# A part of the slope updates of a recurrence moved from VectorE to GpSimd

## The chip, the cores and the metric

The kernel runs on one core of one Trainium2 chip. The core has TensorE (PE in the profile), VectorE (DVE), ScalarE (ACT), GpSimd (POOL) and the SyncE queue (SP), which issues DMAs. The metric is the device time of one execution in microseconds.

## The reference

The reference is two transformer layers on 4 sequences of 512 tokens with width 128: causal attention with 16 heads, a mixture of 8 experts, then a layer with a memory matrix, and a second mixture. Each is followed by a layer norm. Only the third part matters here:

```python
def step(M, kv):
    k_t, v_t = kv
    v_pred = jnp.einsum('bf,bfd->bd', k_t, M)
    surprise = jnp.linalg.norm(v_t - v_pred, axis=-1, keepdims=True)
    delta = k_t[:, :, None] * v_t[:, None, :]
    M = M + eta_c[None, :, None] * surprise[:, :, None] * delta
    return (_ln2(M), None)
M, _ = jax.lax.scan(step, M0, (kT, vT))
```

`_ln2` takes the mean of the matrix away and divides by its standard deviation. The 512 steps follow each other: the surprise of a step depends on the memory that the step before left.

## The kernel before, in words

The 512 steps are cut into 32 chunks (`NCH`) of 16 steps (`CH`). Inside a chunk the matrix is not updated. The kernel instead keeps, for each of the 4 sequences on one partition each, a row `level` of 38 numbers (`NR`): for each step of the chunk a linear term and a squared term of its surprise, and the variance and the scale behind them. A step with index t does this:

- `clamp(t)` on VectorE computes `y` and `step_w` from `level` and `tau`, the scale.
- ScalarE takes a square root, which gives `w`, the weight of the step, and announces it with the semaphore `w_made`.
- `add_square(t)` on VectorE computes `partial` from `level` and the square of the weight.
- `add_linear(t)` on VectorE computes the new `level` from `partial`, `w` and row t of `slope`. ScalarE computes the next `tau` at the same time.
- `turn_slopes(t)` on VectorE corrects the rows of `slope` that belong to later steps: row r, for every r above t, gets `w` times a table `now` added, in the columns 2t+3, 2t+5, ... up to 37. That is (15 - t) rows of (18 - t) elements on 4 partitions.
- `carry_eps(t)` updates two numbers of `level`. Then the next step begins with `clamp(t + 1)`.

Row r of `slope` is first read by `add_linear(r)`. The table `slope` of a chunk is a DMA's copy of a constant table, into which VectorE and ScalarE copy sums that TensorE made: rows 0 to 3 by VectorE (announced by `scan_chain`), rows 4 to 15 by ScalarE (`lin_kept`), and three columns of all rows by VectorE (`slope_ready`). `turn_slopes(0)` waits for `lin_kept`. Both `slope` and `now` are there twice, and a chunk c uses the copy `half` = c % 2.

VectorE's instructions stand in the order of the code: all of a step before the next step. Every `scalar_tensor_tensor` goes through the helper `stt`, which is line L1212 for all of them, and every `tensor_tensor` through `tt`, L1209. They are told apart by the names of their tiles. GpSimd does the scaling of the attention's probabilities (L477), some powers and copies before the recurrence, and two products of tables (L509). In its program the next instruction behind those products (L512) waits for the end of the recurrence.

Of the kernel before, what the change touches and what calls it, by code (L numbers as in the profile page):

```python
# [5 lines left out]
def seq_postln_kernel(nc, ins, out, scratch):  # L6
# [60 lines left out]
    with ExitStack() as ctx:  # L67
# [57 lines left out]
        with ExitStack() as A:  # L125
# [87 lines left out]
            token_gate = k_flat[:, 192:192 + 6 * ST].rearrange("p (k t) -> p k t", k=2)  # L213
            be1_rows = q_exp[0:EX, :]
            before = k_exp[:, :, :].rearrange("p a f -> p (a f)")[:, 0:P]
            zero_rows, ones_p = (gm_rows[:, :, :].rearrange("p a f -> p (a f)")[:, n * P:(n + 1) * P] for n in range(2))
# [31 lines left out]
            sem, "logits_done logits_kept shifted gate_exp gate_made".split())  # L248
        mem_loaded, k_low, k_exped, kv_kept, q_done, q_kept, T_staged, gram_done, gram_kept = map(
            sem, "mem_loaded k_low k_exped kv_kept q_done q_kept T_staged gram_done gram_kept".split())  # L250
        rms_T, k_done, v_done, v_kept, k_made, kT_done, kT_kept, vT_done, vT_kept, q_low, q_exped = map(
            sem, "rms_T k_done v_done v_kept k_made kT_done kT_kept vT_done vT_kept q_low q_exped".split())
        rows_sent, gram_sent, consts_ready, tab_chain, tab_pool, eta_set = map(
# [4 lines left out]
            sem, "kv_prods_done products_done spread_made lin_done lin_kept scan_chain y_made w_made T_made tau_made".split())  # L258
        partial_made, slope_ready, rescaled, rho_made, rho_out, rho_kept, mem_scaled, wT_done, wT_kept = map(
            sem, "partial_made slope_ready rescaled rho_made rho_out rho_kept mem_scaled wT_done wT_kept".split())  # L260
        w_rows_made, mem_added, mem_set, root_made, ggT_done, ggT_kept, cross_done, cross_kept, xw_made = map(
# [6 lines left out]
            sem, "var2_made rstd2_made normed2 x2_T x2_stored late_weights vw_done vw_kept".split())  # L268
        memT_done, memT_kept, mw_done, mw_kept, mo_done, mo_kept = map(
            sem, "memT_done memT_kept mw_done mw_kept mo_done mo_kept".split())  # L270
        d_loaded, h1_done, h1_kept, gateT_done, gateT_kept, be_done, be_kept, stored, rms_var, rms_normed = map(
# [43 lines left out]
        def flat(ap):  # L315
            return ap.rearrange("p a d -> p (a d)")
# [152 lines left out]
        def _(pool):  # L469
# [88 lines left out]
        def _(pe):  # L558
# [203 lines left out]
            for c in range(NCH):  # L762
# [20 lines left out]
                if c == NCH - 1:  # L783
                    for b in range(B):
                        m = pe.matmul(banks[6][0:b32, b * D:(b + 1) * D], vT_all[:, c, b, :], woutT[:, :], start=True, stop=True)
                    m.then_inc(vw_done, 1)
                    pe.wait_ge(mem_scaled, c)
                    pe.wait_ge(lin_kept, c)
                    for b in range(B):
                        m = pe.transpose(banks[5][:, b * F:(b + 1) * F], mem[:, b, :], ident[0:F, 0:F])  # L790
                    m.then_inc(memT_done, 1)
                    pe.wait_ge(memT_kept, 1)
                    for b in range(B):
                        pe.matmul(banks[4][0:F, b * D:(b + 1) * D], memT[:, b, :], woutT[:, :], start=(b == 0), stop=False)
# [271 lines left out]
        def _(dve):  # L1066
# [78 lines left out]
            def memory_inputs(b, at):  # L1145
# [30 lines left out]
                if at == 4:  # L1176
                    dve.wait_ge(k_done, b + 1)
                    dve.tensor_scalar(flat(k_exp[:, :, :]), banks[5][:, 0:ST * F], 0.0, None, ALU.min).then_inc(k_low, 1)
                    dve.wait_ge(q_done, b + 1)
                    dve.tensor_scalar(q_exp[:, :], banks[4][0:F, :], 0.0, None, ALU.min).then_inc(q_low, 1)  # L1180
                if at == 5:
                    dve.wait_ge(k_exped, b + 1)
                    dve.wait_ge(kT_done, b)
                    stt(flat(k_rows[:, :, :]), banks[5][:, 0:ST * F], 0.0, flat(k_exp[:, :, :]), ALU.max, ALU.add).then_inc(k_made, 1)
                    dve.wait_ge(q_exped, b + 1)
                    stt(qT[:, b * S:(b + 1) * S], banks[4][0:F, :], 0.0, q_exp[:, :], ALU.max, ALU.add).then_inc(q_kept, 1)
                    dve.wait_ge(k_made, b + 1)
# [188 lines left out]
            for c in range(NCH):  # L1376
# [35 lines left out]
                def turn_slopes(u):  # L1412
                    s = slope[:, half, u + 1:CH, 2 * u + 3:NR:2]
                    j0, nt, nu = Z_TILES[u // GROUP]
                    first = Z_AT[u // GROUP] + (u - j0) * nt * nu
                    z = now[0:B, half, first:first + nt * nu].rearrange("p (t u) -> p t u", t=nt)[:, u + 1 - j0:nt, u - j0:nu]
                    counted(stt(s, z, w[:, 0, u:u + 1], s, ALU.mult, ALU.add))
# [296 lines left out]
        def _(act):  # L1714
# [37 lines left out]
            def memory_inputs(b, at):  # L1752
# [8 lines left out]
                if at == 5:  # L1761
                    act.wait_ge(k_low, b + 1)
                    act.activation(k_exp[:, :, :], k_exp[:, :, :], ACT.Exp).then_inc(k_exped, 1)
                    act.wait_ge(q_low, b + 1)
                    act.activation(q_exp[:, :], q_exp[:, :], ACT.Exp).then_inc(q_exped, 1)
# [50 lines left out]
            for c in range(NCH):  # L1816
# [18 lines left out]
                for t in range(CH):  # L1835
# [32 lines left out]
                    if t == 7 + B and c == NCH - 1:  # L1868
                        act.wait_ge(memT_done, 1)
                        act.activation(flat(memT[:, :, :]), banks[5][:, 0:B * F], ACT.Copy).then_inc(memT_kept, 1)  # L1870
                    if t == 6 + B and c < NCH - 1:
# [163 lines left out]
```

## Time and profile before

| | us |
|---|---|
| median of 3 runs | 1596.53 |
| lowest and highest of them | 1595.54 and 1596.73 |
| the profiled execution | 1595.52 |
| its span | 1593.5 |
| VectorE busy in the span | 1070.0 |
| GpSimd busy in the span | 355.4 |

The span is the time from the first to the last instruction in the trace, and 2.0 us of the profiled execution lie around it. Busy times of engines overlap each other, so they do not add up to the span.

### The profile page before, as it was taken

What the parts mean: (1) busy time and instruction counts of PE and PEld (TensorE: products, weight loads), DVE (VectorE), ACT (ScalarE), POOL (GpSimd) and SP (SyncE); (2) the same over time, 40 slices, a digit from 0 to 9 for tenths busy, and PEclk for the clock granted to TensorE, in tenths of its full rate; (3) what the DMA queues carried; (4) which work ended last, traced back from release to release, by engine and by line L of the source; (5) the groups of instructions that cost most, each with busy time, mean ns of one, the idle gap of its engine ahead of it and who ended that gap; (6) DMA issues with size and microseconds to landing.
All of it is one profiled execution on the core that took longest, in us unless ns stands there. A gap on an engine that the chain in (4) does not pass through costs nothing.

```text
span 1593.5 us, 28505 instructions
## 1 busy us (share of the span) xinstructions
PE 1132.1 (71%) x8460; PEld 797.1 (50%) x8460; DVE 1070.0 (67%) x5316; ACT 836.2 (52%) x2596; POOL 355.4 (22%) x358
## 2 busy tenths in 40 slices
PE   7999999999989951555655565556555654897666
PEld 3665666656667741333433343334333433586554
DVE  3555555556365448888889988998898888442224
ACT  3655655555523431666566656665666566334332
POOL 4675766766420010000000000000000000122104
PEclk9999999999999985555555555555555555799998
DMA  4000000000001133300000000000000000012111
GB/s 167 2 1 1 1 1 2 1 2 1 7 1 37 37 71 98 118 8 7 8 7 8 7 9 7 7 7 9 7 7 8 9 7 3 1 44 80 32 32 47
DMA packets 50377, 36.20 MB, mean 23 GB/s; under 512 B 26784, under 2 KB 46120, under 8 KB 49456
## 3 DMA queue, kind: packets, MB, share of 16 engines
q1 hardware_dynamic: 47728, 30.92, 6.8%
q0 software_dynamic: 1536, 3.15, 0.6%
q8 instruction: 69, 1.13, 0.3%
q14 instruction: 84, 0.69, 0.1%
q10 hardware_dynamic: 960, 0.31, 0.1%
HBM read 18.91 MB, written 13.97 MB: 21 GB/s over the span
## 4 chain that ended last, share of the span: by engine, by line
DVE 43%; PE 10%; issue 4%; POOL 2%; ACT 2%; DMA 1%; DVEq 1%; SPq 1%; POOLq 0%; ACTq 0%
DVE level L1212 12%; DVE partial L1212 8%; DVE slope L1212 7%; DVE step_w L1212 4%; DVE y L1212 4%; PE bank L999 2%; PE bank L1014 2%; PE bank L849 2%; PE bank L840 1%; PE bank L959 1%; POOL now L532 1%; POOL scratch_slots L525 1%; ACT tau L1845 1%; DVE tR L1611 1%; PE bank L970 1%
## 5 line engine op out<-in xcount | busy, mean ns | idle before, releaser
L477 POOL TENSOR_SCALAR probs<-probs,row_stats 128x512 f32<-128x512 f32 (+3 forms) x256 | 273.5, 1083 | 142.9 <-DVE row_stats L1225 142.8
L1837 ACT ACTIVATE w<-level,y 4x2 f32<-4x2 f32 x512 | 151.7, 296 | 210.6 <-DVE y L1212 189.6
L1722 ACT ACTIVATE probs<-masked,row_stats 128x512 f32<-128x512 f32 (+3 forms) x256 | 141.6, 554 | 166.1 <-DVE row_stats L1118 165.3
L1845 ACT ACTIVATE tau<-w,partial,slope 4x1 f32<-4x1 f32 x480 | 185.0, 386 | 80.1 <-DVE partial L1212 38.3
L512 POOL TENSOR_TENSOR rho<-level,neg_half 4x1 f32<-4x1 f32 x1 | 0.5, 538 | 752.2 <-DVE level L1490 752.2
L1212 DVE SCALAR_TENSOR_TENSOR slope<-now,w,slope 4x270 f32<-4x270 f32 (+14 forms) x480 | 150.1, 313 | 11.3 <-ACT slope L1852 10.7
L814 PE MATMUL bank<-kg_all,mem 64*128 64x32 f32 x248 | 59.2, 400 | 123.6 <-ACT mem L1825 123.6
L1212 DVE SCALAR_TENSOR_TENSOR level<-slope,w,partial 4x36 f32<-4x36 f32 (+15 forms) x512 | 117.1, 229 | 24.4 <-DVE partial L1212 2.2
L1212 DVE SCALAR_TENSOR_TENSOR partial<-now,step_w,level 4x36 f32<-4x36 f32 (+15 forms) x512 | 116.8, 228 | 17.1
L1118 DVE CUSTOM_DVE_ANT_0 masked<-bank,mask 128x512 f32<-128x512 f32 (+3 forms) x256 | 114.9, 486 | 7.6 <-PE bank L587 6.5
L814 PEld LDWEIGHTS bank<-kg_all,mem 64*128 64x128 f32 x248 | 55.1, 324 | 126.8 <-ACT mem L1825 126.8
L587 PE MATMUL bank<-qk_pair 64*128 64x256 f32 (+3 forms) x512 | 105.6, 489 | 13.2 <-DVE row_stats L1118 12.3
L1212 DVE SCALAR_TENSOR_TENSOR level<-now,level 4x2 f32<-4x2 f32 (+1 forms) x514 | 104.4, 203 | 3.9 <-DMA lin_tab<-scratch_r 3.8
L614 PE MATMUL bank<-probsT,v_pair 128*64 128x128 f32 x1280 | 98.4, 283 | 0.0
L600 PE MATMUL bank<-ident,probs 128*128 128x128 f32 x640 | 96.7, 281 | 0.8 <-POOL probs L477 0.8
L1212 DVE SCALAR_TENSOR_TENSOR y<-level,tau 4x1 f32<-4x1 f32 x481 | 96.7, 201 | 0.0
L1212 DVE SCALAR_TENSOR_TENSOR step_w<-level,tau 4x1 f32<-4x1 f32 x481 | 96.5, 201 | 0.0
L1111 DVE COPY qk_pair<-bank 128x512 f32<-128x512 f32 x64 | 43.8, 684 | 78.2 <-PE bank L574 78.2
L614 PEld LDWEIGHTS bank<-probsT,v_pair 128*64 128x64 f32 x1280 | 67.3, 136 | 55.2 <-issue 26.6
L1133 DVE SCALAR_TENSOR_TENSOR x_rows<-bank,gate,x_rows 128x128 f32<-128x128 f32 x128 | 36.0, 344 | 69.5 <-PE bank L661 66.6
L1940 ACT ACTIVATE gram<-bank,k_rows 128x128 f32<-128x128 f32 x152 | 43.3, 370 | 74.5 <-PE bank L999 74.4
L600 PEld LDWEIGHTS bank<-ident,probs 128*128 128x128 f32 x640 | 69.6, 141 | 18.2 <-issue 12.1
(311 smaller groups left out, 2440.3 us busy)
## 6 DMA issues: line engine op xcount, KB each, us to landing
scratch_gram<-gram SPq DMA_DIRECT2D x3, 768.0 KB, 4.0
weights<-in_W SPq DMA_DIRECT2D x2, 1024.0 KB, 12.9
weights<-in_we SPq DMA_DIRECT2D x1, 2048.0 KB, 8.4
spare<-in_we SPq DMA_DIRECT2D x1, 2048.0 KB, 13.0
scratch_y<-vT_all SPq DMA_DIRECT2D x8, 256.0 KB, 2.3
scratch_slots<-gm_rows SPq DMA_DIRECT2D x1, 1472.0 KB
now<-tab SPq DMA_DIRECT2D x32, 45.2 KB
now<-scratch_slots SPq DMA_DIRECT2D x5, 256.0 KB, 4.1
```

Of the source, the lines that this page charges most:

```text
L477: pool.tensor_scalar(probs[:, i % SLOTS, hh, 0:W], probs[:, i % SLOTS, hh, 0:W], row_stats[:, i % 8, hh, 2:3], None, ALU.mult).then_inc(pr ...
L587: pe.matmul(s_bank[(2 * i + hh) % 3][:, 0:(qt + 1) * P], qk_pair[rows, n % 2, 0, qt * P:(qt + 1) * P], qk_pair[rows, n % 2, 1, 0:(qt + 1) ...
L600: t = pe.transpose(t_bank[use % 2][:, at + k * P:at + (k + 1) * P], probs[:, i % SLOTS, hh, k * P:(k + 1) * P], ident[:, :])
L614: m = pe.matmul(pv_bank[hh * E_DIM:(hh + 1) * E_DIM, qt * P:(qt + 1) * P], v_pair[:, n % 3, k, hh * E_DIM:(hh + 1) * E_DIM], probsT[:, n % ...
L814: m = pe.matmul(banks[0][:, b * b32:(b + 1) * b32], mem[:, b, :], kg_all[:, c + 1, b, :], start=True, stop=True)
L1111: dve.tensor_copy(dst, proj_bank[:, :]).then_inc(proj_kept, 1)
L1118: dve.tensor_tensor_reduce(out=masked[:, i % 2, hh, 0:W], in0=s_bank[u % 3][:, 0:W], in1=mask[:, S - W:S], scale=-0.125, scalar=3.0e38, op ...
L1212: return dve.scalar_tensor_tensor(out=out, in0=a, scalar=scalar, in1=c, op0=op0, op1=op1)
L1722: act.activation(probs[:, i % SLOTS, hh, 0:W], masked[:, i % 2, hh, 0:W], ACT.Exp, bias=row_stats[:, i % 8, hh, 0:1], scale=-1.0, accum_ou ...
L1837: act.activation(w[:, :, t:t + 1], level[:, 2 * t + 1:2 * t + 2].unsqueeze(1).to_broadcast([B, 2, 1]), ACT.Sqrt, bias=y[:, t:t + 1], scale ...
L1845: act.activation(tau[:, t + 1:t + 2], w[:, 0, t:t + 1], ACT.Sqrt, bias=partial[:, new:new + 1], scale=slope[:, half, t, new:new + 1]).then ...
L1940: s = act.activation(hid_ring[:, n % 3, ft * P:(ft + 1) * P], banks[n % 3][:, ft * P:(ft + 1) * P], ACT.Silu, bias=slot_bias[:, g, ft, j:j ...
```

## The change

In each chunk GpSimd now turns rows 10 to 15 of `slope` (`FAR_ROW` = 10) in steps 0 to 4 (`FAR_STEPS` = 5). Each turn is two instructions there: a `tensor_scalar` that writes `now` times `w` into a new small tile `far_part` (a part of the tile `k_exp`, by which name the rows show it), and a `tensor_tensor` that adds it to `slope`. It waits for `w_made` of each step, for the tables of the chunk, and for `lin_kept`. In these steps VectorE's `turn_slopes` does the rows up to 9 alone. Its turn of step 5 does all rows again and waits for `far_turned`, that is for GpSimd's fifth addition. Some pairs of semaphores elsewhere become one, with the same waits at the same places.

```diff
+    FAR_ROW, FAR_STEPS = 10, 5
...
+            far_part = k_exp[0:B, :, :].rearrange("p a f -> p (a f)")[:, P:P + (CH - FAR_ROW) * (CH + 2)].rearrange(
+                "p (t u) -> p t u", u=CH + 2)
...
+        def turns_of(half, u):
+
+            j0, nt, nu = Z_TILES[u // GROUP]
+            first = Z_AT[u // GROUP] + (u - j0) * nt * nu - j0 * nu
+            return now[0:B, half, first:first + (nt + j0) * nu].rearrange("p (t u) -> p t u", t=nt + j0)[:, :, u - j0:nu]
...
+            for c in range(NCH):
+                half, n0 = c % 2, c * CH
+                pool.wait_ge(tab_in[half], landed(c))
+                pool.wait_ge(slope_ready, c + 1)
+                for u in range(FAR_STEPS):
+                    s = slope[:, half, FAR_ROW:CH, 2 * u + 3:NR:2]
+                    part = far_part[:, :, 0:NU - 1 - u]
+                    pool.wait_ge(w_made, n0 + u + 1)
+                    if u == 0 and c >= 1:
+                        pool.wait_ge(lin_kept, c)
+                    pool.tensor_scalar(part, turns_of(half, u)[:, FAR_ROW:CH, :], w[:, 0, u:u + 1], None, ALU.mult).then_inc(far_part_made, 1)
+                    pool.wait_ge(far_part_made, c * FAR_STEPS + u + 1)
+                    pool.tensor_tensor(s, s, part, ALU.add).then_inc(far_turned, 1)
+                    pool.wait_ge(far_turned, c * FAR_STEPS + u + 1)
             pool.wait_ge(rescaled, NCH)
...
                 def turn_slopes(u):
-                    s = slope[:, half, u + 1:CH, 2 * u + 3:NR:2]
-                    j0, nt, nu = Z_TILES[u // GROUP]
-                    first = Z_AT[u // GROUP] + (u - j0) * nt * nu
-                    z = now[0:B, half, first:first + nt * nu].rearrange("p (t u) -> p t u", t=nt)[:, u + 1 - j0:nt, u - j0:nu]
+                    end = FAR_ROW if u < FAR_STEPS else CH
+                    if u == FAR_STEPS:
+                        dve.wait_ge(far_turned, FAR_STEPS * (c + 1))
+                    s = slope[:, half, u + 1:end, 2 * u + 3:NR:2]
+                    z = turns_of(half, u)[:, u + 1:end, :]
                     counted(stt(s, z, w[:, 0, u:u + 1], s, ALU.mult, ALU.add))
```

On GpSimd's list before, the products of tables are followed at once by the power behind the recurrence:

```order
300 L505 MEMSET gm_rows 128x128 [waits tabs_in]
301 L506 MEMSET gm_rows 128x128
302 L509 TENSOR_TENSOR spare<-tM 128x256 x2
303 L512 TENSOR_TENSOR rho<-level,neg_half 4x1 [waits rescaled]
304 L516 TENSOR_TENSOR rstd<-var_eps,neg_half 128x4 [waits var2_made]
```

In the changed kernel ten instructions for each of the 32 chunks stand between L509 and L512. Here is where the second chunk's begin:

```order
313 L530 TENSOR_SCALAR k_exp<-now,w 4x108 [waits w_made,slope_ready,lin_kept,tab_in1,far_turned]
314 L532 TENSOR_TENSOR slope<-slope,k_exp 4x6x18 [waits far_part_made]
315 L530 TENSOR_SCALAR k_exp<-now,w 4x6x17 [waits w_made,far_turned]
316 L532 TENSOR_TENSOR slope<-slope,k_exp 4x6x17 [waits far_part_made]
317 L530 TENSOR_SCALAR k_exp<-now,w 4x6x16 [waits w_made,far_turned]
318 L532 TENSOR_TENSOR slope<-slope,k_exp 4x6x16 [waits far_part_made]
319 L530 TENSOR_SCALAR k_exp<-now,w 4x6x15 [waits w_made,far_turned]
320 L532 TENSOR_TENSOR slope<-slope,k_exp 4x6x15 [waits far_part_made]
321 L530 TENSOR_SCALAR k_exp<-now,w 4x6x14 [waits w_made,far_turned]
322 L532 TENSOR_TENSOR slope<-slope,k_exp 4x6x14 [waits far_part_made]
```

So the multiplications and additions follow each other strictly: each waits for the one before it through a semaphore.

On VectorE the second chunk's turns before are these, of steps 0, 4 and 5, each with the instruction ahead of it (`add_linear` of the step):

```order
1209 L1212 SCALAR_TENSOR_TENSOR level<-slope,w,partial 4x36 [waits scan_chain,w_made,partial_made,slope_ready]
1210 L1212 SCALAR_TENSOR_TENSOR slope<-now,w,slope 4x15x18 [waits lin_kept]
...
1234 L1212 SCALAR_TENSOR_TENSOR level<-slope,w,partial 4x28 [waits w_made,partial_made]
1235 L1212 SCALAR_TENSOR_TENSOR slope<-now,w,slope 4x11x14
...
1242 L1212 SCALAR_TENSOR_TENSOR level<-slope,w,partial 4x26 [waits w_made,partial_made]
1243 L1212 SCALAR_TENSOR_TENSOR slope<-now,w,slope 4x10x13
```

The same places in the changed kernel:

```order
1209 L1235 SCALAR_TENSOR_TENSOR level<-slope,w,partial 4x36 [waits scan_chain,w_made,partial_made,slope_ready]
1210 L1235 SCALAR_TENSOR_TENSOR slope<-now,w,slope 4x9x18 [waits lin_kept]
...
1234 L1235 SCALAR_TENSOR_TENSOR level<-slope,w,partial 4x28 [waits w_made,partial_made]
1235 L1235 SCALAR_TENSOR_TENSOR slope<-now,w,slope 4x5x14
...
1242 L1235 SCALAR_TENSOR_TENSOR level<-slope,w,partial 4x26 [waits w_made,partial_made]
1243 L1235 SCALAR_TENSOR_TENSOR slope<-now,w,slope 4x10x13 [waits far_turned]
```

No instruction of VectorE came or went; the turns of steps 0 to 4 are six rows shorter, and that of step 5 has a wait.

## Rows read from the trace of the kernel before

**Rows 1.** The page: busy time by engine, and the chain that ended last.

```profile
PE 1132.1 (71%) x8460; PEld 797.1 (50%) x8460; DVE 1070.0 (67%) x5316; ACT 836.2 (52%) x2596; POOL 355.4 (22%) x358
...
DVE level L1212 12%; DVE partial L1212 8%; DVE slope L1212 7%; DVE step_w L1212 4%; DVE y L1212 4%; PE bank L999 2%; PE bank L1014 2%; PE bank L849 2%; PE bank L840 1%; PE bank L959 1%; POOL now L532 1%; POOL scratch_slots L525 1%; ACT tau L1845 1%; DVE tR L1611 1%; PE bank L970 1%
```

**Rows 2.** Busy time in two stretches: one chunk's steps 0 to 4, and the recurrence.

```profile
core 0: us, PE busy (x) PEld busy (x) DVE busy (x) ACT busy (x) POOL busy (x), PEclk, DMA share, GB/s
650.60:657.30 6.70, 4.87 (x23) 2.77 (x22) 6.34 (x34) 3.35 (x11) 0.00 (x0) 0.50 0.06 11
...
640.00:1340.00 700.00, 395.68 (x3244) 273.88 (x3244) 626.43 (x3522) 433.70 (x1501) 0.00 (x0) 0.50 0.05 13
```

**Rows 3.** The rescaling that ends each chunk: count, first and last start.

```profile
L1490 DVE TENSOR_SCALAR level<-level,rho x32: 216/217/218, 645.9 to 1353.8; 4x2 f32<-4x2 f32 x32
```

**Rows 4.** Timeline of the second chunk: start, us, engine, instruction, idle before.

```profile
650.25 0.33 ACT L1852 ACTIVATE slope<-bank 4x192 f32<-4x192 f32 x1
650.61 0.49 DVE L1212 SCALAR_TENSOR_TENSOR slope<-now,w,slope 4x270 f32<-4x270 f32 x1 [0.35 <-ACT slope L1852]
...
651.80 0.39 ACT L1845 ACTIVATE tau<-w,partial,slope 4x1 f32<-4x1 f32 x1
...
651.97 0.45 DVE L1212 SCALAR_TENSOR_TENSOR slope<-now,w,slope 4x238 f32<-4x238 f32 x1
652.35 0.20 DVE L1212 SCALAR_TENSOR_TENSOR level<-now,level 4x2 f32<-4x2 f32 x1
652.48 0.20 DVE L1212 SCALAR_TENSOR_TENSOR y<-level,tau 4x1 f32<-4x1 f32 x1
...
652.84 0.24 DVE L1212 SCALAR_TENSOR_TENSOR partial<-now,step_w,level 4x32 f32<-4x32 f32 x1
...
653.12 0.24 DVE L1212 SCALAR_TENSOR_TENSOR level<-slope,w,partial 4x32 f32<-4x32 f32 x1
...
657.30 0.34 DVE L1212 SCALAR_TENSOR_TENSOR slope<-now,w,slope 4x130 f32<-4x130 f32 x1
```

**Rows 5.** The turns by shape in the recurrence: count, busy us, mean ns.

```profile
L1212 DVE SCALAR_TENSOR_TENSOR slope<-now,w,slope 4x270 f32<-4x270 f32 x26 | 12.7, 489 | 8.9 <-ACT slope L1852 8.9
...
L1212 DVE SCALAR_TENSOR_TENSOR slope<-now,w,slope 4x154 f32<-4x154 f32 x26 | 9.4, 361 | 0.0
...
L1212 DVE SCALAR_TENSOR_TENSOR slope<-now,w,slope 4x70 f32<-4x70 f32 x26 | 7.1, 274 | 0.0
```

**Rows 6.** GpSimd's instructions by shape: count, busy us, mean ns.

```profile
L477 POOL TENSOR_SCALAR probs<-probs,row_stats 128x512 f32<-128x512 f32 x64 | 99.4, 1564 | 49.4 <-DVE row_stats L1225 49.4
...
L477 POOL TENSOR_SCALAR probs<-probs,row_stats 128x128 f32<-128x128 f32 x64 | 37.8, 603 | 64.3 <-DVE row_stats L1225 64.3
...
L509 POOL TENSOR_TENSOR spare<-tM 128x256 f32<-128x256 f32 x2 | 1.5, 748 | 0.0
```

**Rows 7.** Timeline ahead of the recurrence, GpSimd's fills beside a VectorE instruction.

```profile
441.31 7.81 DVE L1252 TENSOR_SCALAR x_rows<-x_rows,mv,rstd 128x128 f32<-128x128 f32 x3
...
446.92 1.80 POOL L489 MEMSET vT_all<- 128x2048 f32 x1
448.78 0.13 POOL L491 MEMSET pick<- 128x1 f32 x1
```

**Rows 8.** That VectorE instruction over the span: ns least/median/most.

```profile
L1252 DVE TENSOR_SCALAR x_rows<-x_rows,mv,rstd x16: 327/342/7495, 136.8 to 449.0; 128x128 f32<-128x128 f32 x16
```

**Rows 9.** Timeline in the attention, GpSimd beside VectorE instructions with two inputs.

```profile
160.22 0.16 DVE L1225 RECIPROCAL row_stats<-row_stats 128x2 f32<-128x2 f32 x1
160.48 3.10 POOL L477 TENSOR_SCALAR probs<-probs,row_stats 128x512 f32<-128x512 f32 x2 [3.12 <-DVE row_stats L1225]
...
161.58 0.18 DVE L1094 TENSOR_TENSOR gate<-gate,either 128x32 f32<-128x32 f32 x1
...
162.23 0.53 DVE L1097 TENSOR_TENSOR gate<-gate,gate_sum 128x32 f32<-128x32 f32 x1
```

**Rows 10.** The last of them over the span: ns least/median/most.

```profile
L1097 DVE TENSOR_TENSOR gate<-gate,gate_sum x6: 191/388/525, 162.2 to 1439.3; 128x32 f32<-128x32 f32 x5, 128x96 f32<-128x96 f32 x1
```

More of the change, by code:

```diff
@@ L248, in seq_postln_kernel @@
             sem, "logits_done logits_kept shifted gate_exp gate_made".split())
[L249 to L252, printed above, removed]
+        mem_loaded, kq_low, kq_exped, kv_kept, q_done, q_kept, T_staged, gram_done, gram_kept = map(
+            sem, "mem_loaded kq_low kq_exped kv_kept q_done q_kept T_staged gram_done gram_kept".split())
+        rms_T, k_done, v_done, v_kept, k_made, kT_done, kT_kept, vT_done, vT_kept = map(
+            sem, "rms_T k_done v_done v_kept k_made kT_done kT_kept vT_done vT_kept".split())
         rows_sent, gram_sent, consts_ready, tab_chain, tab_pool, eta_set = map(
@@ L258, in seq_postln_kernel @@
             sem, "kv_prods_done products_done spread_made lin_done lin_kept scan_chain y_made w_made T_made tau_made".split())
-        partial_made, slope_ready, rescaled, rho_made, rho_out, rho_kept, mem_scaled, wT_done, wT_kept = map(
-            sem, "partial_made slope_ready rescaled rho_made rho_out rho_kept mem_scaled wT_done wT_kept".split())
+        partial_made, slope_ready, rescaled, far_turned, far_part_made, rho_made, rho_out, rho_kept, mem_scaled, wT_done, wT_kept = map(
+            sem, "partial_made slope_ready rescaled far_turned far_part_made rho_made rho_out rho_kept mem_scaled wT_done wT_kept".split())
         w_rows_made, mem_added, mem_set, root_made, ggT_done, ggT_kept, cross_done, cross_kept, xw_made = map(
@@ L268, in seq_postln_kernel @@
             sem, "var2_made rstd2_made normed2 x2_T x2_stored late_weights vw_done vw_kept".split())
-        memT_done, memT_kept, mw_done, mw_kept, mo_done, mo_kept = map(
-            sem, "memT_done memT_kept mw_done mw_kept mo_done mo_kept".split())
+        mw_done, mw_kept, mo_done, mo_kept = map(
+            sem, "mw_done mw_kept mo_done mo_kept".split())
         d_loaded, h1_done, h1_kept, gateT_done, gateT_kept, be_done, be_kept, stored, rms_var, rms_normed = map(
@@ L790, in _ @@
                         m = pe.transpose(banks[5][:, b * F:(b + 1) * F], mem[:, b, :], ident[0:F, 0:F])
-                    m.then_inc(memT_done, 1)
-                    pe.wait_ge(memT_kept, 1)
+                    m.then_inc(vw_done, 1)
+                    pe.wait_ge(vw_kept, 2)
                     for b in range(B):
@@ L1177, in memory_inputs @@
                     dve.wait_ge(k_done, b + 1)
-                    dve.tensor_scalar(flat(k_exp[:, :, :]), banks[5][:, 0:ST * F], 0.0, None, ALU.min).then_inc(k_low, 1)
+                    dve.tensor_scalar(flat(k_exp[:, :, :]), banks[5][:, 0:ST * F], 0.0, None, ALU.min).then_inc(kq_low, 1)
                     dve.wait_ge(q_done, b + 1)
-                    dve.tensor_scalar(q_exp[:, :], banks[4][0:F, :], 0.0, None, ALU.min).then_inc(q_low, 1)
+                    dve.tensor_scalar(q_exp[:, :], banks[4][0:F, :], 0.0, None, ALU.min).then_inc(kq_low, 1)
                 if at == 5:
-                    dve.wait_ge(k_exped, b + 1)
+                    dve.wait_ge(kq_exped, 2 * b + 1)
                     dve.wait_ge(kT_done, b)
                     stt(flat(k_rows[:, :, :]), banks[5][:, 0:ST * F], 0.0, flat(k_exp[:, :, :]), ALU.max, ALU.add).then_inc(k_made, 1)
-                    dve.wait_ge(q_exped, b + 1)
+                    dve.wait_ge(kq_exped, 2 * b + 2)
                     stt(qT[:, b * S:(b + 1) * S], banks[4][0:F, :], 0.0, q_exp[:, :], ALU.max, ALU.add).then_inc(q_kept, 1)
@@ L1761, in memory_inputs @@
                 if at == 5:
[L1762 to L1765, printed above, removed]
+                    act.wait_ge(kq_low, 2 * b + 1)
+                    act.activation(k_exp[:, :, :], k_exp[:, :, :], ACT.Exp).then_inc(kq_exped, 1)
+                    act.wait_ge(kq_low, 2 * b + 2)
+                    act.activation(q_exp[:, :], q_exp[:, :], ACT.Exp).then_inc(kq_exped, 1)
                     act.wait_ge(v_done, b + 1)
@@ L1868, in _ @@
                     if t == 7 + B and c == NCH - 1:
-                        act.wait_ge(memT_done, 1)
-                        act.activation(flat(memT[:, :, :]), banks[5][:, 0:B * F], ACT.Copy).then_inc(memT_kept, 1)
+                        act.wait_ge(vw_done, 2)
+                        act.activation(flat(memT[:, :, :]), banks[5][:, 0:B * F], ACT.Copy).then_inc(vw_kept, 1)
                     if t == 6 + B and c < NCH - 1:
```

## The prediction

> **What bounds the kernel now.** I read the page first. VectorE is busy for 1070 us of the span, more than any engine but TensorE, and the chain that ended last names VectorE's `level`, `partial`, `slope`, `step_w` and `y` on top, 35% of the span together; `slope` alone has 7% [rows 1]. Those five are the recurrence. The busy times by stretch show it: between 640 and 1340 us VectorE works 626 of 700 us and GpSimd not at all [rows 2]. The rescaling that ends a chunk starts at 645.9 us for the first chunk and at 1353.8 us for the last, so 31 chunks take 707.9 us, 22.8 us each [rows 3].
>
> Then the timeline of one chunk, to see which wait ends last inside a step. Step 1 runs from its `add_linear` at about 651.80 to that of step 2 at 653.12, 1.32 us. The new `tau` is there at 651.80 + 0.39 = 652.19, but `y`, its reader, starts only at 652.48, because VectorE has first the turn (651.97) and `carry_eps` (652.35) to do [rows 4]. So the turn is on the path: ScalarE has 0.29 us to spare. From the turn of step 0 (650.61) to that of step 5 (657.30) the chunk takes 6.69 us, and VectorE is busy for 6.34 of 6.70 there [rows 2, 4]. The turn of step 0 does wait, 0.35 us, for ScalarE's copy into `slope` [rows 4]; it still does so afterwards.
>
> **What the change takes from VectorE.** Six rows of each turn in steps 0 to 4: 6 x (18 + 17 + 16 + 15 + 14) = 480 elements of each partition in a chunk. The turn takes 489 ns for 270 elements, 361 for 154 and 274 for 70 [rows 5], which is (489 - 274) / 200 = 1.075 ns for an element. 480 x 1.075 = 0.516 us in a chunk, 16.5 us in 32. Each turn becomes about 0.1 us shorter, less than the 0.29 us that `tau` has to spare, so all of this is on the path. If nothing else happened, the profiled execution would come to 1595.5 - 16.5 = 1579.0 us.
>
> **What it adds on GpSimd.** Five multiplications and five additions in a chunk, each waiting for the one before. No row shows them, so I bound them. Multiplications: GpSimd's `tensor_scalar` takes 603 ns for 128 elements and 1564 for 512 [rows 6], 2.50 ns for an element and 283 ns on top; five come to 5 x 0.283 + 480 x 0.0025 = 2.61 us. Additions: the one row with two inputs has 748 ns for 256 elements [rows 6]. In proportion to the elements, 480 x 748 / 256 = 1.40 us; at that time each, 3.74 us; with the same 283 ns on top, 1.82 ns for an element and 2.29 us, which I take because its fixed part has a row. Handing over: GpSimd to itself 0.06 us (448.78 against 446.92 + 1.80) [rows 7], VectorE to GpSimd 0.10 us (160.48 against 160.22 + 0.16) [rows 9]; ten of them are 0.6 to 1.0 us. The chain takes 4.6 to 7.4 us, likeliest 5.7.
>
> It may start when `lin_kept` is there, at 650.25 + 0.33 = 650.58, and must end before the turn of step 5, at 657.30 - 0.52 = 656.78 [rows 4]: 6.2 us. The last pair starts no earlier than `w` of step 4, one step (1.3 us) ahead of that turn, and takes some 1.1 us. So by itself GpSimd ends in time, with 0.2 to 0.5 us to spare. Behind VectorE's new wait at step 5 stand the turn and all that follows in the chunk; a late GpSimd is paid in full.
>
> **What the two do to each other.** Before, GpSimd is idle in the whole recurrence; now it reads SBUF for most of steps 0 to 4, while VectorE runs instructions with two SBUF inputs back to back. The trace has one place with such a pair. In the attention GpSimd does two `tensor_scalar` of 512 elements from 160.48 on, 3.10 us together, so the second begins at about 160.48 + 3.10 - 1.56 = 162.02. VectorE's L1097, with two SBUF inputs, starts at 162.23 and takes 0.53 us, where it takes 0.19 at its quickest [rows 9, 10]: 0.34 us lost, the work itself begun at about 162.76 - 0.19 = 162.57, which is 0.55 us into GpSimd's instruction. L1094, as large and also with two inputs, starts 1.10 us into the first GpSimd instruction and takes 0.18 us: nothing lost [rows 9]. So GpSimd holds such an instruction up during an early part of its own, at most 0.55 us for 512 elements. In proportion that is 1.07 ns for an element read. The multiplication reads 480 elements a chunk and the addition two times 480: 1.55 us of holding. An instruction that comes upon a hold loses only the rest of it; L1097 lost 0.34 of 0.55, or 62%. VectorE is busy 95% of the time here, so nearly every hold finds one. I take 0.62 x 1.55 = 0.96 us lost in a chunk. Bounds: nothing, if the holds fall into the parts of VectorE's instructions that need no input; 1.55 us, if each is lost whole; and the whole of GpSimd's 4.9 us, if it holds VectorE from start to end, as happened with L1252 beside GpSimd's fills: one of its executions took 7.5 us instead of 0.34 [rows 7, 8]. That one has a single input and met writes, so it is a far row.
>
> On this the Trainium skill, "SBUF — State Buffer", section "Who interferes with whom", speaks against the change: a VectorE instruction with two SBUF inputs contends with a GpSimd instruction that reads SBUF, and whoever comes first keeps the shared ports for the whole instruction. L1097 agrees with the first half; L1094 does not agree with "the whole instruction". By the skill's rule the loss would be some 4.9 us a chunk, by the row 0.96.
>
> **The sum.** A chunk: 0.96 - 0.52 = 0.44 us longer; 32 chunks: 14.2 us (from the unrounded terms). 1595.5 + 14.2 = 1609.7 us for an execution like the profiled one, which is 1.0 us below the median; so 1611 us. The renamed semaphores elsewhere cost nothing: no instruction of TensorE, ScalarE or SP moves, and the waits are the same.
>
> **The rivals.**
>
> Faster: the holds do not cost much. GpSimd's instructions have 96 elements on average, not 512, on 4 partitions, and VectorE's small instructions spend little of their 0.2 us reading; if less than 0.4 us is lost, the saving wins. At no loss the median comes to 1580 us; at 0.3 us lost to 1590. For it speaks that TensorE and ScalarE have slack behind a shorter turn; against it L1097.
>
> Even: a loss between 0.42 and 0.62 us, within 0.1 us a chunk of the saving, gives 1593 to 1600.
>
> GpSimd late: if its chain takes 7.35 us, the upper bound, it ends at 657.93 and the turn of step 5 starts at about 658.0 instead of 657.30, 0.7 us later than before, whatever VectorE saved: 0.7 x 32 = 22 us, 1619. It decides from a chain of 6.2 us on; VectorE's own stalls lie beside this wait. VectorE in turn may slow GpSimd, which lengthens the chain.
>
> Held for whole instructions: 4.9 - 0.5 = 4.4 us a chunk, 141 us, 1737. L1094 speaks against it.
>
> **The numbers.** My forecast, slower through holds of 0.62 to 1.55 us, 0.43 (1600 to 1630); faster 0.35; even 0.11; GpSimd late 0.07; whole instructions 0.04. A difference under 0.2%, 3 us, cannot be told from none here. Faster 0.35, same 0.11, slower 0.54. The likeliest case alone is 1600 to 1630; with the faster case whole and GpSimd late beside longer holds, the range is 1579 to 1640, which leaves out the last case and the far ends.
>
> **What the changed profile would show.** The turns of 162, 136, 112, 90 and 70 elements: 274 to 373 ns if unhindered. Where my forecast is right, the turns, `partial`, `level` and `y` of steps 0 to 4 have means above those of the same shapes in steps that GpSimd does not touch, by about 1 us a chunk together, and the turn of step 5 hardly waits for GpSimd. With the faster rival these means stay, and the distance from turn 0 to turn 5 falls from 6.69 to 6.2 us. With GpSimd late VectorE stands idle ahead of the turn of 130 elements, released by GpSimd. I am wrong above all if a hold for 96 elements is not in proportion to one for 512, or if the small instructions slip past it.

## The result and the profile after

The changed kernel takes 1614.94 us (median of 4 runs, 1613.48 to 1618.16) against 1596.03 us before, measured beside it: a ratio of 1.0122, 95% interval 1.0104 to 1.014. The forecast was 1611 us.

The page of the changed kernel, the lines of busy time by engine and the chain that ended last:

```profile
PE 1137.5 (71%) x8460; PEld 801.3 (50%) x8460; DVE 1088.0 (67%) x5316; ACT 836.0 (52%) x2596; POOL 507.0 (31%) x678
...
DVE level L1235 12%; DVE partial L1235 8%; DVE slope L1235 6%; DVE step_w L1235 5%; DVE y L1235 5%; PE bank L1022 3%; PE bank L1037 2%; PE bank L872 2%; PE bank L863 1%; PE bank L982 1%; DVE tR L1635 1%; PE bank L993 1%; POOL now L555 1%; ACT tau L1869 1%; DVE rho_diag L1498 1%
```

GpSimd has 320 instructions and 152 us more than in [rows 1]. VectorE has the same 5316 instructions, of which 160 have become shorter, and yet is busy 18 us longer. Its `slope` falls from 7% of the chain to 6%, while `step_w` and `y`, which nobody edited, rise from 4% to 5%.

The rescaling that ends each chunk, in the changed kernel (count, first and last start):

```profile
L1514 DVE TENSOR_SCALAR level<-level,rho x32: 216/216/217, 647.2 to 1372.9; 4x2 f32<-4x2 f32 x32
```

A chunk takes (1372.9 - 647.2) / 31 = 23.41 us where [rows 3] gave 22.84. The last of them starts 19.1 us later than before, and the whole span is 19.5 us longer: the loss is in the recurrence and spread over all chunks. Within a chunk it is in steps 0 to 4. This is the busy time between the turn of step 0 and that of step 5 in the second chunk:

```profile
core 0: us, PE busy (x) PEld busy (x) DVE busy (x) ACT busy (x) POOL busy (x), PEclk, DMA share, GB/s
651.96:659.25 7.29, 4.86 (x23) 2.76 (x22) 6.93 (x33) 3.34 (x11) 4.76 (x10) 0.50 0.04 9
```

7.29 us, 0.6 longer than in [rows 2, 4], although VectorE has 480 elements less to do there. The timeline of the same stretch shows what became longer:

```profile
651.96 0.38 DVE L1235 SCALAR_TENSOR_TENSOR slope<-now,w,slope 4x162 f32<-4x162 f32 x1 [0.35 <-ACT slope L1876]
652.12 0.63 POOL L530 TENSOR_SCALAR k_exp<-now,w 4x108 f32<-4x108 f32 x1 [17.11 <-ACT slope L1876]
652.26 0.30 DVE L1235 SCALAR_TENSOR_TENSOR level<-now,level 4x2 f32<-4x2 f32 x1
...
652.83 0.41 POOL L532 TENSOR_TENSOR slope<-slope,k_exp 4x108 f32<-4x108 f32 x1
652.85 0.44 DVE L1235 SCALAR_TENSOR_TENSOR partial<-now,step_w,level 4x34 f32<-4x34 f32 x1
...
653.99 0.40 POOL L532 TENSOR_TENSOR slope<-slope,k_exp 4x102 f32<-4x102 f32 x1
654.04 0.36 DVE L1235 SCALAR_TENSOR_TENSOR step_w<-level,tau 4x1 f32<-4x1 f32 x1
...
655.21 0.42 POOL L532 TENSOR_TENSOR slope<-slope,k_exp 4x96 f32<-4x96 f32 x1
655.29 0.35 DVE L1235 SCALAR_TENSOR_TENSOR y<-level,tau 4x1 f32<-4x1 f32 x1
...
656.79 0.41 POOL L532 TENSOR_TENSOR slope<-slope,k_exp 4x90 f32<-4x90 f32 x1
656.88 0.34 DVE L1235 SCALAR_TENSOR_TENSOR step_w<-level,tau 4x1 f32<-4x1 f32 x1
...
658.00 0.40 DVE L1498 TENSOR_SCALAR rho_diag<-ident,rho 4x4 f32<-4x4 f32 x1
658.01 0.36 POOL L532 TENSOR_TENSOR slope<-slope,k_exp 4x84 f32<-4x84 f32 x1
...
659.25 0.34 DVE L1235 SCALAR_TENSOR_TENSOR slope<-now,w,slope 4x130 f32<-4x130 f32 x1
```

Each of GpSimd's additions has one VectorE instruction beside it that is too long, and the two end together: the addition at 652.83 + 0.41 = 653.24, `partial` at 653.29; 654.39 and 654.40; 655.63 and 655.64; 657.20 and 657.22; 658.37 and 658.40. A `y` or `step_w` of one element takes 0.34 to 0.36 us instead of the usual 0.20, `partial` 0.44 instead of 0.24. The last of the five is not one of the recurrence's `scalar_tensor_tensor` instructions but `rho_diag`, which multiplies a small table by a factor from SBUF: 0.40 us instead of 0.21. Together the five lose 0.20 + 0.16 + 0.15 + 0.14 + 0.19 = 0.84 us. The products cost less: the one at 652.12 costs the `carry_eps` beside it 0.1 us and nothing later. The last addition ends at 658.37, and the turn of step 5, which waits for it, starts at 659.25 with no idle time ahead: GpSimd is 0.9 us early.

The shapes of VectorE in the changed kernel, in the recurrence (count, busy us, mean ns), show the same over many chunks:

```profile
L1235 DVE SCALAR_TENSOR_TENSOR partial<-now,step_w,level 4x34 f32<-4x34 f32 x25 | 11.0, 442 | 0.9
...
L1235 DVE SCALAR_TENSOR_TENSOR slope<-now,w,slope 4x162 f32<-4x162 f32 x25 | 9.4, 376 | 8.5 <-ACT slope L1876 8.5
L1235 DVE SCALAR_TENSOR_TENSOR slope<-now,w,slope 4x136 f32<-4x136 f32 x25 | 8.9, 354 | 0.0
...
L1235 DVE SCALAR_TENSOR_TENSOR slope<-now,w,slope 4x90 f32<-4x90 f32 x25 | 8.4, 335 | 0.0
...
L1235 DVE SCALAR_TENSOR_TENSOR partial<-now,step_w,level 4x36 f32<-4x36 f32 x25 | 6.1, 244 | 0.9
```

`partial` of 34 elements stands beside the first addition of a chunk and takes 442 ns on average; the one of 36 elements, a step earlier and before GpSimd begins, takes 244.

GpSimd's own instructions there, longest and shortest of each kind:

```profile
L530 POOL TENSOR_SCALAR k_exp<-now,w 4x108 f32<-4x108 f32 x31 | 19.6, 633 | 532.4 <-ACT slope L1876 532.4
...
L530 POOL TENSOR_SCALAR k_exp<-now,w 4x84 f32<-4x84 f32 x31 | 14.9, 482 | 7.5 <-ACT w L1861 7.5
L532 POOL TENSOR_TENSOR slope<-slope,k_exp 4x96 f32<-4x96 f32 x31 | 13.0, 418 | 2.6
...
L532 POOL TENSOR_TENSOR slope<-slope,k_exp 4x84 f32<-4x84 f32 x30 | 10.8, 361 | 2.5
```

### The profile page after: what moved, and what is told of

It reads as the page before. It is cut to its first block, busy times and chain, and to the rows that moved or that the text cites. A ratio compares the mean times of both kernels' runs of the same rounds, so it can differ in the third digit from the quotient of the medians.

```text
span 1613.0 us, 29017 instructions
## 1 busy us (share of the span) xinstructions
PE 1137.5 (71%) x8460; PEld 801.3 (50%) x8460; DVE 1088.0 (67%) x5316; ACT 836.0 (52%) x2596; POOL 507.0 (31%) x678
## 4 chain that ended last, share of the span: by engine, by line
DVE 44%; PE 12%; issue 4%; ACT 2%; POOL 1%; DMA 1%; DVEq 1%; ACTq 0%; POOLq 0%; SPq 0%
DVE level L1235 12%; DVE partial L1235 8%; DVE slope L1235 6%; DVE step_w L1235 5%; DVE y L1235 5%; PE bank L1022 3%; PE bank L1037 2%; PE bank L872 2%; PE bank L863 1%; PE bank L982 1%; DVE tR L1635 1%; PE bank L993 1%; POOL now L555 1%; ACT tau L1869 1%; DVE rho_diag L1498 1%
## 5 line engine op out<-in xcount | busy, mean ns | idle before, releaser
L530 POOL TENSOR_SCALAR k_exp<-now,w 4x108 f32<-4x108 f32 (+4 forms) x160 | 87.5, 547 | 593.0 <-ACT slope L1876 532.4
L1235 DVE SCALAR_TENSOR_TENSOR slope<-now,w,slope 4x70 f32<-4x70 f32 (+13 forms) x480 | 135.8, 283 | 11.0 <-ACT slope L1876 10.7
L1235 DVE SCALAR_TENSOR_TENSOR partial<-now,step_w,level 4x36 f32<-4x36 f32 (+15 forms) x512 | 123.0, 240 | 17.1
L1235 DVE SCALAR_TENSOR_TENSOR step_w<-level,tau 4x1 f32<-4x1 f32 x481 | 106.1, 221 | 0.0
L1235 DVE SCALAR_TENSOR_TENSOR y<-level,tau 4x1 f32<-4x1 f32 x481 | 101.6, 211 | 0.0
```

Of the source, the lines that this page charges most:

```text
L530: pool.tensor_scalar(part, turns_of(half, u)[:, FAR_ROW:CH, :], w[:, 0, u:u + 1], None, ALU.mult).then_inc(far_part_made, 1)
L1235: return dve.scalar_tensor_tensor(out=out, in0=a, scalar=scalar, in1=c, op0=op0, op1=op1)
```

## The experiments

Four theories were set against each other. A: GpSimd's reads of SBUF hold up VectorE's instructions with two SBUF inputs, the more the more elements are read. B: the waits and hand-overs cost the time, whatever GpSimd reads. C: VectorE is held from start to end of each GpSimd instruction. D: any access of GpSimd holds VectorE, writes too. The first three kernels leave out part of the computation. Each group of four kernels was measured beside the kernel before on the same chip; its median was 1598.24 us in the first group, 1598.69 in the second and 1597.92 in the third.

**The saving alone.**

```diff
-            for c in range(NCH):
...
-                    if u == FAR_STEPS:
-                        dve.wait_ge(far_turned, FAR_STEPS * (c + 1))
```

> VectorE turns only rows up to 9 in steps 0 to 4, as in the change, and GpSimd's turns are left out with VectorE's wait for them; rows 10 to 15 are left unturned in those steps, so part of the computation is missing. It measures the saving by itself: every theory expects 16.5 us less than before, about 1579.5 us, with turn 0 to turn 5 in 6.2 us.

Measured: 1581.61 us, ratio 0.9899 (0.9881 to 0.9917). The saving is 16.6 us, as computed from the shapes; this kernel has the merged semaphores of the change too, so they cost nothing that can be told. All that the change lost, it lost through GpSimd: 18.9 + 16.6 = 35.5 us, 1.11 us a chunk.

**Products alone, additions alone.**

```diff
-                    pool.tensor_tensor(s, s, part, ALU.add).then_inc(far_turned, 1)
-                    pool.wait_ge(far_turned, c * FAR_STEPS + u + 1)
...
-                        dve.wait_ge(far_turned, FAR_STEPS * (c + 1))
+                        dve.wait_ge(far_part_made, FAR_STEPS * (c + 1))
```

> As the change, but GpSimd only multiplies; its additions into the slopes are left out, and VectorE's wait at step 5 is for the fifth product. Theory A (GpSimd's reads hold VectorE's instructions with two SBUF inputs, in proportion to the elements read): a third of the loss, 0.32 us a chunk, 10 us above the kernel with the short turns alone, about 1590. Theory B (the loss comes from the waits and hand-overs, whatever GpSimd reads): half of the hand-overs remain, some 17 us above it, 1597. Theory C (VectorE is held from start to end of each GpSimd instruction): 2.7 us of products a chunk, of which 62% are lost, 54 us above it, 1633.

Measured: 1589.25 us, ratio 0.9942 (0.9922 to 0.9963); 7.6 us above the short turns alone. The other half:

```diff
-                    pool.tensor_scalar(part, turns_of(half, u)[:, FAR_ROW:CH, :], w[:, 0, u:u + 1], None, ALU.mult).then_inc(far_part_made, 1)
-                    pool.wait_ge(far_part_made, c * FAR_STEPS + u + 1)
```

> As the change, but GpSimd only adds (an old content of the small tile); its products are left out. Theory A: two thirds of the loss, 0.64 us a chunk, 20 us above the kernel with the short turns alone, about 1600; the trace of the change, where the additions' ends and the ends of stretched VectorE instructions fall together, says rather more than two thirds, up to 1608. Theory B: 1597, as with the products alone. Theory C: 2.0 us of additions a chunk, 62% lost, 40 us above it, 1619.

Measured: 1616.06 us, ratio 1.0109 (1.0086 to 1.0132); 34.5 us above the short turns alone, as much as both together. So B, which had both halves equal, is out. C is out for the products, which take longer (482 to 633 ns against 361 to 418) and cost less than a quarter; for the additions its 1619 came nearer than A's 1600 to 1608. A's sizes were off too: I had given the additions two thirds. The costs of the two halves do not add up to that of the change, because an addition without its product starts earlier in the step and meets other instructions of VectorE. The timeline of the products alone shows the difference:

```profile
653.44 0.64 POOL L530 TENSOR_SCALAR k_exp<-now,w 4x108 f32<-4x108 f32 x1 [17.21 <-ACT slope L1874]
653.59 0.30 DVE L1233 SCALAR_TENSOR_TENSOR level<-now,level 4x2 f32<-4x2 f32 x1
653.82 0.20 DVE L1233 SCALAR_TENSOR_TENSOR y<-level,tau 4x1 f32<-4x1 f32 x1
653.95 0.20 DVE L1233 SCALAR_TENSOR_TENSOR step_w<-level,tau 4x1 f32<-4x1 f32 x1
```

and that of the additions alone:

```profile
656.09 0.47 DVE L1233 SCALAR_TENSOR_TENSOR level<-slope,w,partial 4x34 f32<-4x34 f32 x1
656.11 0.40 POOL L530 TENSOR_TENSOR slope<-slope,k_exp 4x102 f32<-4x102 f32 x1 [0.62 <-ACT w L1859]
656.49 0.34 DVE L1233 SCALAR_TENSOR_TENSOR slope<-now,w,slope 4x136 f32<-4x136 f32 x1
```

Beside the product VectorE loses 0.1 us in `carry_eps`, which starts 0.15 us into it, and the two instructions that start before it ends at 654.08 run at full speed. Beside the addition `add_linear`, which began with it, ends at 656.56, 0.05 us after it.

**Both beside VectorE's full turns.** VectorE turns all rows again; the addition reads `now` instead of `slope`, into the small tile; VectorE's wait moves to step 9.

```diff
-                    pool.tensor_tensor(s, s, part, ALU.add).then_inc(far_turned, 1)
+                    pool.tensor_tensor(part, turns_of(half, u)[:, FAR_ROW:CH, :], part, ALU.add).then_inc(far_turned, 1)
...
-                    end = FAR_ROW if u < FAR_STEPS else CH
-                    if u == FAR_STEPS:
+                    end = CH
+                    if u == FAR_STEPS + 4:
```

> VectorE turns all rows, as before the change, and GpSimd does the same ten instructions a chunk beside it on data that nobody uses (the addition reads the table instead of the slopes); VectorE waits for GpSimd only at step 9, where it has long ended. So nothing is saved and no wait is added. Theory A: the loss by itself, 1.0 to 1.1 us a chunk, 31 to 35 us above before, 1627 to 1631. Theory B: no wait of VectorE for GpSimd in the way, at most a few us above before, 1596 to 1600. Theory C: 62% of 4.7 us a chunk, 93 us above before, 1689.

Measured: 1629.34 us, ratio 1.0197 (1.0178 to 1.0216), 31.1 us above before. The loss is there without any wait of VectorE for GpSimd in the way and without any shared result. The first product of a chunk is longer here than in the change:

```profile
L530 POOL TENSOR_SCALAR k_exp<-now,w 4x108 f32<-4x108 f32 x30 | 22.3, 745 | 511.4 <-ACT slope L1876 511.4
```

It starts beside VectorE's turn of step 0, which has 270 elements here and 162 in the change. The product takes 112 ns more (745 against 633), and 108 elements of that turn take 108 x 1.075 = 116 ns. So VectorE seems to hold GpSimd too.

**One element each.** As the kernel above, with `part[:, 0, 0:1]` and `turns_of(half, u)[:, FAR_ROW, 0:1]` as operands.

> As the kernel with both instructions beside VectorE's full turns, but each of the ten GpSimd instructions of a chunk handles one element instead of 84 to 108; all waits and increments stay. Theory A, hold by elements read: next to nothing, 1596 to 1600. Theory A with a fixed hold for each instruction: most of the 31 us remain, 1615 to 1628. Theory B (waiting and announcing by GpSimd slows the others): all 31 us remain, 1627.

Measured: 1601.32 us, ratio 1.0012 (1.0002 to 1.0023). Ten instructions a chunk with all their waits cost some 2 us in all; the size of the operands makes the rest.

**Fills.** As both beside, with each of the ten instructions a fill.

```diff
+                    pool.memset(rms_rows[0:B, :, :].rearrange("p a f -> p (a f)")[:, 0:448], 1.0).then_inc(far_part_made, 1)
...
+                    pool.memset(rms_rows[0:B, :, :].rearrange("p a f -> p (a f)")[:, 0:448], 2.0).then_inc(far_turned, 1)
```

> As the kernel with both instructions beside VectorE's full turns, but all ten GpSimd instructions of a chunk are fills of 448 elements, about as long (some 0.4 us) and without any input. Theory A (GpSimd's reads hold VectorE's instructions with two SBUF inputs): no loss but for the few single-input instructions, 1596 to 1602. Theory D (any access by GpSimd holds VectorE, reads or writes): as with both instructions or more, 1627 or above. Theory B: 1627.

Measured: 1598.94 us, ratio 1.0011 (0.9998 to 1.0023): no difference from before that can be told. GpSimd by shape in this kernel:

```profile
L530 POOL MEMSET rms_rows<- 4x448 f32 x155 | 71.5, 461 | 558.7 <-ACT slope L1876 524.2 <-ACT w L1861 31.2
L532 POOL MEMSET rms_rows<- 4x448 f32 x155 | 71.5, 461 | 8.9
```

143 us of GpSimd in the recurrence, almost as much as the change brought, leave the chain of `scalar_tensor_tensor` instructions at full speed, but for the two behind `rho_diag`. For these instructions D is out. `rho_diag` itself is held by a fill, in every chunk. Here it is before (ns least/median/most), with the fills, and in the timeline beside the fill that starts with it; the last line is the rescaling that ends each chunk:

```profile
L1474 DVE TENSOR_SCALAR rho_diag<-ident,rho x32: 207/208/208, 633.5 to 1341.5; 4x4 f32<-4x4 f32 x32
L1498 DVE TENSOR_SCALAR rho_diag<-ident,rho x32: 491/496/500, 635.0 to 1345.6; 4x4 f32<-4x4 f32 x32
657.85 0.50 DVE L1498 TENSOR_SCALAR rho_diag<-ident,rho 4x4 f32<-4x4 f32 x1
657.86 0.46 POOL L532 MEMSET rms_rows<- 4x448 f32 x1
L1514 DVE TENSOR_SCALAR level<-level,rho x32: 216/216/218, 647.5 to 1358.0; 4x2 f32<-4x2 f32 x32
```

`rho_diag` takes 496 ns instead of 208 and ends at 658.35, the fill at 658.32. So a `tensor_scalar` of VectorE can be held by a GpSimd instruction that only writes, as L1252 seemed to be in [rows 7, 8]. Little of it reaches the time: a chunk takes (1358.0 - 647.5) / 31 = 22.92 us in this profiled execution instead of 22.84, some 2.6 us in all, which the interval of the ratio leaves room for.

**Eight columns.** A step from 10 on reads only the odd columns behind its own index, so GpSimd needs to turn 8 of them.

```diff
-                    s = slope[:, half, FAR_ROW:CH, 2 * u + 3:NR:2]
-                    part = far_part[:, :, 0:NU - 1 - u]
+                    s = slope[:, half, FAR_ROW:CH, 2 * FAR_ROW + 3:NR:2]
+                    part = far_part[:, :, 0:NU - 1 - FAR_ROW]
...
-                    pool.tensor_scalar(part, turns_of(half, u)[:, FAR_ROW:CH, :], w[:, 0, u:u + 1], None, ALU.mult).then_inc(far_part_made, 1)
+                    pool.tensor_scalar(part, turns_of(half, u)[:, FAR_ROW:CH, FAR_ROW - u:], w[:, 0, u:u + 1], None, ALU.mult).then_inc(far_part_made, 1)
```

> The change, but GpSimd turns of rows 10 to 15 only the last eight odd columns, those that a step from 10 on reads: 48 elements in each step instead of 84 to 108, 240 a chunk instead of 480, with the same saving on VectorE. Theory A, hold by elements read: half of the loss of 35 us, 1581.5 + 17.5 = 1599. Theory A with a fixed hold for each instruction: 1615, as the change. Theory B: 1615.

Measured: 1596.02 us, ratio 0.9984 (0.9974 to 0.9994). The loss falls from 35.5 to 16.6 - 2.7 = 13.9 us, 39%, for half of the elements, a little more than in proportion; saving and loss nearly cancel.

**The product twice.** As both beside, with the addition replaced by the same product.

> As the kernel with both instructions beside VectorE's full turns, but the addition is replaced by the same product once more, so GpSimd has ten one-input instructions of 84 to 108 elements a chunk and works longer (some 5.3 us). Theory A, where the addition costs more because it reads two inputs: twice the loss of the products alone, 15 us, 1611 to 1613. If the second instruction of each pair cost more because of its place in the step: 1627. Theory C (held for GpSimd's whole time): above 1629, since GpSimd is busy longer.

Measured: 1610.88 us, ratio 1.0073 (1.0056 to 1.009). Ten one-input instructions cost 12 us (15 expected) where five of each kind cost 31, though they occupy GpSimd longer. So the addition is not dear for its place in the step. What is left is its second input; an addition is also another instruction than a product, and no run parts the two.

**Other partitions.** A pair of kernels as both beside, in which GpSimd reads the constant table `tab` with a fixed factor, on partitions 0 to 3 and on 64 to 67.

```diff
-                    part = far_part[:, :, 0:NU - 1 - u]
+                    part = k_exp[64:64 + B, :, :].rearrange("p a f -> p (a f)")[:, P:P + 6 * (NU - 1 - u)]
+                    table = tab[64:64 + B, 0:6 * (NU - 1 - u)]
...
+                    pool.tensor_scalar(part, table, 0.5, None, ALU.mult).then_inc(far_part_made, 1)
...
+                    pool.tensor_tensor(part, table, part, ALU.add).then_inc(far_turned, 1)
```

> As the kernel with both instructions beside VectorE's full turns, but GpSimd reads another table with a constant factor, on partitions 0 to 3, where VectorE's tiles of the recurrence also are; the control for the next kernel. Theory A: as before with both beside, 31 us above before, 1628; up to 4 us less, as the factor is no longer read.

> The same on partitions 64 to 67, where VectorE reads nothing in the steps. If the hold is on VectorE's input path as a whole: the same 31 us as on partitions 0 to 3. If it is a conflict over the same partitions: as before, 1598.

Measured: 1628.29 us, ratio 1.02 (1.0172 to 1.0227), and 1630.06 us, ratio 1.0205 (1.018 to 1.023). It makes no difference that the two engines read disjoint partitions. The timeline of the kernel on partitions 64 to 67:

```profile
658.15 0.38 POOL L533 TENSOR_TENSOR k_exp<-tab,k_exp 4x96 f32<-4x96 f32 x1
658.20 0.35 DVE L1236 SCALAR_TENSOR_TENSOR level<-now,level 4x2 f32<-4x2 f32 x1
...
659.69 0.37 POOL L533 TENSOR_TENSOR k_exp<-tab,k_exp 4x90 f32<-4x90 f32 x1
659.70 0.14 DVE L1496 RECIPROCAL rho<-tau 4x1 f32<-4x1 f32 x1
659.78 0.29 DVE L1236 SCALAR_TENSOR_TENSOR level<-now,level 4x2 f32<-4x2 f32 x1
```

Again the two end together, at 658.53 and 658.55. The last three lines show that it depends on VectorE's instruction too: beside the next addition a `RECIPROCAL`, which has one input, takes the 0.14 us that it takes without GpSimd, and `carry_eps`, which starts 0.08 us after it, is held until 660.07, where the addition ends at 660.06. The products, here with a fixed factor, take a larger share of the loss than before: beside them `add_linear` with 32 elements takes 346 ns on average instead of 241.

**Without GpSimd.** What these runs ask for is an engine that shares nothing with VectorE's inputs. ScalarE multiplies, TensorE adds the products and the old slopes in a free part of a PSUM bank, and VectorE makes its turn of step 5 from there, into the last odd columns of the far rows. These are ScalarE's part, behind `tau` of each step, TensorE's, and VectorE's, ahead of `add_square`:

```diff
+                    if t < FAR_STEPS:
+                        act.wait_ge(tab_in[half], landed(c))
+                        act.activation(far_parts[:, t, :, :], turns_of(half, t)[:, FAR_ROW:CH, FAR_ROW - t:], ACT.Copy,
+                                       scale=w[:, 0, t:t + 1]).then_inc(far_part_made, 1)
...
+                pe.matmul(far_sum, ident[0:B, 0:B], slope[:, half, FAR_ROW:CH, 2 * FAR_ROW + 3:NR:2], start=True, stop=False)
+                for u in range(FAR_STEPS - 1):
+                    pe.wait_ge(far_part_made, c * FAR_STEPS + u + 1)
+                    pe.matmul(far_sum, ident[0:B, 0:B], far_parts[:, u, :, :], start=False, stop=False)
...
-                    end = FAR_ROW if u < FAR_STEPS else CH
...
+                    end = FAR_ROW if u <= FAR_STEPS else CH
...
+                    if t == FAR_STEPS:
+                        dve.wait_ge(far_turned, c + 1)
+                        far_z = turns_of(half, t)[:, FAR_ROW:CH, FAR_ROW - t:]
+                        counted(stt(slope[:, half, FAR_ROW:CH, 2 * FAR_ROW + 3:NR:2], far_z, w[:, 0, t:t + 1], far_sum, ALU.mult, ALU.add))
```

> A version without GpSimd: ScalarE multiplies (rows 10 to 15, the last eight odd columns), TensorE adds the five products and the old slopes in a free part of a PSUM bank, and VectorE adds its turn of step 5 from there; no step has a third engine on VectorE's inputs. Theory A: the saving stays, 0.52 us a chunk less some 0.1 us for one more VectorE instruction, 13 us below before, ratio 0.992. If the extra work of ScalarE, which makes w and tau, is in the way instead: 0.2 us for each of five steps, at worst 32 us back, ratio 1.01.

> As the version with ScalarE and TensorE, but from row 8 on (the last ten odd columns), so VectorE has 664 elements a chunk less in steps 0 to 5 instead of 510. Theory A: 0.56 us a chunk saved, 18 us below before, ratio 0.989. If ScalarE is in the way: as for row 10 or worse.

Measured: with rows from 10 on 1582.59 us, ratio 0.9906 (0.988 to 0.9932); from 8 on 1579.17 us, ratio 0.9878 (0.9851 to 0.9905). Both beat the kernel before and the change, by 15.3 and 18.8 us against the kernel before, where theory A said 13 and 18. They turn only the last odd columns, so the kernel to set beside them is that of the eight columns, 0.9984. The timeline of the second, step 1 of the second chunk, and the instruction added to VectorE in step 5:

```profile
653.75 0.39 ACT L1870 ACTIVATE tau<-w,partial,slope 4x1 f32<-4x1 f32 x1
653.75 0.24 DVE L1234 SCALAR_TENSOR_TENSOR level<-slope,w,partial 4x34 f32<-4x34 f32 x1
653.92 0.31 DVE L1234 SCALAR_TENSOR_TENSOR slope<-now,w,slope 4x102 f32<-4x102 f32 x1
654.04 0.34 ACT L1882 ACTIVATE rms_rows<-now,w 4x80 f32<-4x80 f32 x1
...
654.52 0.30 ACT L1862 ACTIVATE w<-level,y 4x2 f32<-4x2 f32 x1
...
654.93 0.24 DVE L1234 SCALAR_TENSOR_TENSOR level<-slope,w,partial 4x32 f32<-4x32 f32 x1
...
659.35 0.28 DVE L1234 SCALAR_TENSOR_TENSOR slope<-now,w,bank 4x80 f32<-4x80 f32 x1
```

The step takes 654.93 - 653.75 = 1.18 us where [rows 4] show 1.32. ScalarE's product lies between `tau` and the next `w`, and no idle time stands ahead of the added instruction.

## Why the prediction was right

Where the time goes was right: `slope` is on the path, and the saving came out at 16.6 us against 16.5 computed from [rows 5].

GpSimd's own time was right within its bounds: five products take 633 + 567 + 513 + 544 + 482 = 2.74 us (2.61 computed), five additions 2.00 us (2.29 taken, 1.40 to 3.74 as bounds). It ends in time, so the rival of a late GpSimd is out; the additions alone, which have no products ahead of them, are no faster.

The hold was the right mechanism; its term was somewhat too small, 1.11 us measured against 0.96. VectorE's instructions in steps 0 to 4 became longer, as the prediction said. The step that failed inside it is "in proportion that is 1.07 ns for an element read", with the multiplication counted as 480 elements and the addition as twice 480. In the change the additions cost 0.84 us a chunk (0.64 computed), which leaves 1.11 - 0.84 = 0.27 us for the products (0.32 computed); run alone, the products cost 0.24 us and the additions, in another place of the step, 1.08. L1097 in [rows 9] had met an instruction with one input, and one with two holds VectorE's two-input instruction until its own end. The two errors partly cancelled, and that the whole term came within 0.15 us is in part luck: it was drawn from one instruction beside 512 elements. Both beside VectorE's full turns gave 0.97 us. With the whole 1.11 the sum would have been 1615 us.

The sentence from the Trainium skill, "SBUF — State Buffer", section "Who interferes with whom", that a VectorE instruction with two SBUF inputs contends with a GpSimd instruction that reads SBUF, and not with one that only writes it, is borne out: the fills left such instructions alone (1.0011), and the one-input `RECIPROCAL` ran unhindered beside an addition. The words "for the whole instruction", which the prediction put on such pairs, stand in that section of the Trainium skill for VectorE's two-port modes. Here they fit the additions, whose partners end with them, and not the products.

The faster rival is out, since the holds cost more than 0.4 us. The rival of VectorE held for whole instructions was right on the additions and wrong on the products, and its price, 4.9 us a chunk and 1737 us, was too high even for the additions: an instruction that ends with a 0.4 us addition has lost only some 0.2 us.

## What to carry to other kernels

Before handing elementwise work to an idle GpSimd, ask what VectorE runs at that time. If it is a chain of small instructions with two SBUF inputs, each GpSimd instruction that reads two inputs holds the instruction beside it until its own end, here 0.14 to 0.20 us lost for each addition of about 0.4 us. The work saved on VectorE, 96 elements on average at 1.075 ns or 0.10 us, is less than that.

Fills did not hold such instructions, but they did hold the one `tensor_scalar` that started with them; one-input instructions cost less than additions. ScalarE products summed by TensorE cost little here: 510 and 664 elements fewer on VectorE are worth 0.55 and 0.71 us a chunk, and 0.48 and 0.59 us were gained, with one instruction added on VectorE. And look for elements that nobody reads: eight columns instead of 14 to 18 took more than half of the loss away.

## What the runs showed of the hardware that was not expected

Four things.

- A one-input GpSimd instruction of 108 elements that took 0.64 us delayed the VectorE instruction that started 0.15 us into it by 0.1 us, and not the one that started 0.38 us into it, while a two-input one of 0.40 us held VectorE's to the end.
- The hold does not ask for shared partitions: reads on partitions 64 to 67 cost a VectorE that works on 0 to 3 as much (1.0205) as reads on 0 to 3 (1.02).
- What VectorE's instruction is decides as well. Beside an addition a one-input `RECIPROCAL` kept its 0.14 us. A `tensor_scalar` with a table and a factor from SBUF went from 0.21 to 0.40 us beside an addition, and to 0.50 us beside a fill, which reads nothing.
- GpSimd's product was longer, 745 ns instead of 633, beside a VectorE turn that was 116 ns longer, so the hold seems to go both ways.
